# The node normalisation of a graph layer: bias folded into the mean, one statistics operation for each window of 128 nodes, ScalarE normalises, products follow each group

## The diff under test

- The bias `b2` no longer is added to `Z` in a pass; it goes into the row that is subtracted as the mean (`shift`). A pass by `dinv` is left ahead of the column sums. After the shift the rows of the last window that hold no node are set to zero.
- The squares are taken for two windows at once, in four buffers instead of two, with the sums in one matmul of 512 columns for each pair.
- `beta` is added to the groups of `x` (four buffers instead of two) instead of to `Z`; three of these seven passes stand ahead of the shift, one behind it, three in the loop.
- Row means, the subtraction of them, the rows' squares on ScalarE and the row scaling on VectorE are gone. VectorE takes `bn_stats` of each window (count, mean and summed squared deviation, for even and odd elements), combines the two halves for a group, and forms `rstd` and `less` = -mean * rstd.
- ScalarE normalises each window in place: `Identity` with scale `rstd` and bias `less`, after the store of `x2` for that group.
- Transposes and products of a pair of windows follow its normalisation, with no copy by VectorE; the weights are widened to 24 columns (`W_gat` and its products with the attention vectors), so that the 8 attention terms come out of the same matmul. ScalarE copies these out, and the table and `xn` are stored group by group.
- The loops are written out instead of looped on the engines. `Z` and `dinv` are allocated ahead of the tables of the convolutions, which are freed before this stage.

Longer runs of removed lines, which the listing above has, and the declarations are left out.

```diff
@@ -1528,40 +1528,44 @@
 def batch_norm(nc, c, ps, x, b2, gamma, beta, wgat, att_src, att_dst, Z, dinv, x2, xn, table):
     T = 2
+    XG = 4
     groups = GROUPS
+    pairs_of = NW // T
+    per = GW // T
+    assert per * groups == pairs_of
     with ExitStack() as ctx:
         def sb(name, shape):
             return ctx.enter_context(nc.sbuf_tensor("b_" + name, shape, F32))
         def sem(name):
             return c["sems"].enter_context(nc.alloc_semaphore("b_" + name))
         rows = sb("rows", [P, 3, D])
         atts = sb("atts", [P, 2, HG])
-        mean = sb("mean", [P, D])
...
         zt = sb("zt", [P, 2, KC, T, P])
-        prod = sb("prod", [P, NW, HG])
         heads = sb("heads", [P, NW, ROW])
...
         s_st2 = [sem(f"st2_{g}") for g in range(groups)]
         with nc.Block() as block:
             @block.sync
@@ -1571,153 +1575,192 @@
                 for n, v in enumerate((att_src, att_dst)):
                     sp.dma_start(atts[:, n, :], v.rearrange("(a h) e -> a (h e)", a=1).to_broadcast([P, HG])).then_inc(s_w, 16)
                 sp.dma_start(wg[:, :, :], wgat.rearrange("(k p) f -> p k f", p=P)).then_inc(s_w, 16)
                 sp.wait_ge(s_xpad, 1)
                 def load(g):
                     n = GW if g < groups - 1 else GW - 1
-                    sp.dma_start(xg[:, g % 2, 0:n, :], node_rows(x, g * GW, n)).then_inc(s_x[g % 2], 16)
+                    sp.dma_start(xg[:, g % XG, 0:n, :], node_rows(x, g * GW, n)).then_inc(s_x[g % XG], 16)
                     if g == groups - 1:
...
+                        sp.dma_start(xg[0:LASTROWS, g % XG, n, :], x[(NW - 1) * P:N, :]).then_inc(s_x[g % XG], 16)
+                for g in range(XG):
+                    load(g)
+                def store_norm(g):
+                    sp.wait_ge(s_norm, (g + 1) * per)
+                    sp.dma_start(node_rows(xn, g * GW, GW), group(Z, g)).then_inc(s_out, 16)
+                def store_heads(g):
+                    sp.wait_ge(s_h, (g + 1) * per)
+                    sp.dma_start(node_rows(table, g * GW, GW), group(heads, g)).then_inc(s_out, 16)
                 for g in range(groups):
                     sp.wait_ge(s_x2, g + 1)
                     sp.dma_start(node_rows(x2, g * GW, GW), group(Z, g)).then_inc(s_st2[g], 16)
...
+                    if g + XG < groups:
+                        load(g + XG)
+                    if g >= 1:
+                        store_norm(g - 1)
+                    if g >= 2:
+                        store_heads(g - 2)
+                store_heads(groups - 2)
+                store_norm(groups - 1)
+                store_heads(groups - 1)
+                sp.wait_ge(s_out, 32 * groups)
             @block.vector
             def _(dve):
                 me = Steps(dve, s_dve)
-                nc.vector.memset(xg[:, (groups - 1) % 2, GW - 1, :], 0.0).then_inc(s_xpad, 1)
+                v = nc.vector
+                def spread(row):
+                    return row[:, None, :].to_broadcast([P, GW, D])
+                def with_beta(g):
+                    dve.wait_ge(s_x[g % XG], 16 * (g // XG + 1 + (g == groups - 1)))
+                    me.did(v.tensor_tensor(xg[:, g % XG, :, :], xg[:, g % XG, :, :], spread(rows[:, 2, :]), ALU.add))
+                def take_stats(g):
+                    at = slice(g * GW, (g + 1) * GW)
+                    dve.wait_ge(s_x2, g + 1)
+                    for w in range(g * GW, (g + 1) * GW):
+                        me.did(v.bn_stats(halves_of[:, w, :], Z[:, w, :]))
+                    me.settle()
+                    me.did(v.tensor_tensor(mid2[:, at], halves_of[:, at, 1], halves_of[:, at, 4], ALU.add))
+                    me.did(v.tensor_tensor(gap[:, at], halves_of[:, at, 1], halves_of[:, at, 4], ALU.subtract))
+                    me.link(v.tensor_tensor(rstd[:, at], halves_of[:, at, 2], halves_of[:, at, 5], ALU.add))
+                    me.did(v.scalar_tensor_tensor(gap[:, at], gap[:, at], 0.25, gap[:, at], ALU.mult, ALU.mult))
+                    me.link(v.tensor_scalar(rstd[:, at], rstd[:, at], 1.0 / D, EPS, ALU.mult, ALU.add))
+                    me.link(v.tensor_tensor(rstd[:, at], rstd[:, at], gap[:, at], ALU.add))
+                    dve.sem_inc(s_ask)
+                def take_scales(g):
+                    at = slice(g * GW, (g + 1) * GW)
+                    w, r, i = rstd[:, at], root[:, at], inv[:, at]
+                    dve.wait_ge(s_root, g + 2)
+                    me.link(v.reciprocal(i, r))
+                    me.link(v.tensor_tensor(r, i, i, ALU.mult))
+                    me.link(v.tensor_tensor(r, r, w, ALU.mult))
+                    me.link(v.tensor_scalar(r, r, -0.5, 1.5, ALU.mult, ALU.add))
+                    me.link(v.tensor_tensor(w, r, i, ALU.mult))
+                    me.link(v.scalar_tensor_tensor(less[:, at], mid2[:, at], -0.5, w, ALU.mult, ALU.mult))
+                    dve.sem_inc(s_n)
+                v.memset(xg[:, (groups - 1) % XG, GW - 1, :], 0.0).then_inc(s_xpad, 1)
+                for g in range(groups):
+                    v.tensor_tensor(group(Z, g), group(Z, g), group(dinv, g)[:, :, None].to_broadcast([P, GW, D]),
+                                    ALU.mult).then_inc(s_y, 1)
                 dve.wait_ge(s_w, 16 * 6)
+                me.did(v.tensor_reduce(real[:, :], c["ident"][:, 0:LASTROWS], AX.X, ALU.add))
+                me.did(v.tensor_copy(wide[:, :, 0:HG], wg[:, :, :]))
+                for n in range(2):
+                    me.link(v.tensor_tensor(weighed[:, :, :], wg[:, :, :], atts[:, n:n + 1, :].to_broadcast([P, KC, HG]), ALU.mult))
+                    me.link(v.tensor_reduce(wide[:, :, HG + n * HEADS:HG + (n + 1) * HEADS],
+                                            weighed[:, :, :].rearrange("p k (h e) -> p k h e", e=NE), AX.X, ALU.add))
+                dve.sem_inc(s_wide)
+                for g in range(XG - 1):
+                    with_beta(g)
+                dve.wait_ge(s_cs, 1)
+                me.link(v.scalar_tensor_tensor(shift[:, :], total[:, 0, 0:D], 1.0 / N, rows[:, 0, :], ALU.mult, ALU.add))
+                me.link(v.tensor_tensor(shift[:, :], rows[:, 0, :], shift[:, :], ALU.subtract))
                 for g in range(groups):
...
+                    m = v.tensor_tensor(group(Z, g), group(Z, g), spread(shift), ALU.add)
+                    if g == groups - 1:
+                        me.link(m)
+                        m = v.tensor_scalar(Z[:, NW - 1, :], Z[:, NW - 1, :], real[:, 0:1], None, ALU.mult)
+                    m.then_inc(s_d, 1)
+                with_beta(XG - 1)
+                dve.wait_ge(s_hsq, pairs_of)
+                me.link(v.tensor_copy(scale[:, :], total[:, 1, 0:D]))
+                me.link(v.tensor_tensor(scale[:, :], scale[:, :], total[:, 1, D:2 * D], ALU.add))
+                me.link(v.tensor_scalar(scale[:, :], scale[:, :], 1.0 / N, EPS, ALU.mult, ALU.add))
+                inverse_root(nc, dve, me, scale[:, :], root[:, :], inv[:, :], s_ask, s_root, 1)
+                me.link(v.tensor_tensor(scale[:, :], scale[:, :], rows[:, 1, :], ALU.mult))
                 for g in range(groups):
...
+                    if g >= XG:
+                        with_beta(g)
+                    me.link(v.tensor_tensor(group(Z, g), group(Z, g), spread(scale), ALU.mult))
+                    v.tensor_tensor(group(Z, g), group(Z, g), xg[:, g % XG, :, :], ALU.add).then_inc(s_x2, 1)
                     if g:
...
+                        take_scales(g - 1)
+                    take_stats(g)
+                take_scales(groups - 1)
             @block.scalar
             def _(act):
...
+                for k in range(pairs_of):
+                    act.wait_ge(s_d, k // per + 1)
+                    if k >= 4:
+                        act.wait_ge(s_hsq, k - 3)
+                    nc.scalar.activation(sq[:, k % 4, :, :], Z[:, k * T:(k + 1) * T, :], ACT.Square).then_inc(s_sq, 1)
                 take_root(nc, act, scale[:, :], root[:, :], s_ask, s_root, 1)
...
+                def normalise(k):
+                    for w in range(k * T, (k + 1) * T):
+                        m = nc.scalar.activation(Z[:, w, :], Z[:, w, :], ACT.Identity, bias=less[:, w:w + 1], scale=rstd[:, w:w + 1])
+                    m.then_inc(s_norm, 1)
+                def copy_turned(k):
                     act.wait_ge(s_tp, k + 1)
-                    if not first:
+                    if k >= 2:
                         act.wait_ge(s_hp, k - 1)
-                    nc.scalar.copy(zt[:, s, :, :, :], tp[:, s, :, :, :]).then_inc(s_zt, 1)
-                pairs(act, NW // T, copy)
+                    nc.scalar.copy(zt[:, k % 2, :, :, :], tp[:, k % 2, :, :, :]).then_inc(s_zt, 1)
+                def copy_heads(k):
+                    act.wait_ge(s_hp, k + 1)
+                    nc.scalar.copy(heads[:, k * T:(k + 1) * T, :], hp[:, k % 2, :, :]).then_inc(s_h, 1)
+                for k in range(pairs_of):
+                    g = k // per
```

(150 more changed lines are left out.)

## What the kernel has to compute

```python
h = segment_sum(msg, dst, N) + b2                              # msg holds the factor dinv[src] * dinv[dst]
mean = h.mean(0); var = ((h - mean) ** 2).mean(0)              # per column, over the nodes
x2 = x + gamma * (h - mean) * rsqrt(var + 1e-5) + beta
xn = (x2 - x2.mean(-1)) / sqrt(x2.var(-1) + 1e-5)              # per node
heads = xn @ W_gat                                             # 256 -> 16 (4 heads x 4)
a_src = (heads.reshape(N, 4, 4) * att_src).sum(-1)             # 4 per node; a_dst likewise
# attention and experts on xn, heads, a_src, a_dst; the result is added to x2
```

## The kernel as it stood

| what | value |
|---|---|
| median of three runs | 6892.45 us (6889.54 to 6893.43) |
| the profiled execution, its own time | 6892.8 us |
| its span in the profile | 6891.1 us |
| first instruction of the stage, next stage's first | 4668.80 us, 5128.63 us |
| busy over the whole span | PE 61%, DVE 51%, ACT 9%, POOL 66% |

### Its profile

One profiled execution on the slowest core, in us unless ns is written; L12 is line 12 of the kernel. 1 busy time (PEld: TensorE's weight loads), 2 busy tenths in 40 slices (PEclk: granted clock), 3 DMA queues, 4 the chain that ended last, 5 costly groups with the idle time before them and its releaser, 6 DMA issues. The chain is left out here.

```text
span 6891.1 us, 60643 instructions
## 1 busy us (share of the span) xinstructions
PE 4184.5 (61%) x15985; PEld 3244.6 (47%) x15985; DVE 3490.6 (51%) x6702; ACT 606.0 (9%) x1648; POOL 4530.6 (66%) x4693
## 2 busy tenths in 40 slices
PE   0255555555655585655555565656079999999800
PEld 0133334343433364444444444444078888888700
DVE  4566555555554465555555555555921222222249
ACT  1000000000000010000000000002212222222200
POOL 5677777777777707777777777770017777777750
PEclk9988787878777787777777877778559999999955
DMA  3333333333333323333333333331522222222256
GB/s 102 116 101 103 103 104 103 104 103 104 104 109 105 105 92 105 105 105 105 105 105 105 105 105 105 105 105 30 190 52 56 63 63 75 66 70 63 67 201 262
DMA packets 372516, 701.92 MB, mean 102 GB/s; under 512 B 99930, under 2 KB 235334, under 8 KB 370950
## 3 DMA queue, kind: packets, MB, share of 16 engines
q0 software_dynamic: 202848, 456.45, 23.4%
q1 hardware_dynamic: 154334, 215.11, 9.4%
q10 hardware_dynamic: 15208, 28.99, 1.1%
HBM read 569.07 MB, written 132.75 MB: 102 GB/s over the span
## 5 line engine op out<-in xcount | busy, mean ns | idle before, releaser
L963 POOL DMA_INDIRECT v_got<-rows,v_ring x1664 | 1572.8, 945 | 660.9 <-issue 494.9
L1112 POOL DMA_INDIRECT u_got<-rows,u_ring x1664 | 1610.4, 968 | 506.7 <-issue 488.1
L1333 PE MATMUL ps<-u_got,u_hot 128*128 128x256 f32 x3328 | 1171.4, 514 | 935.4 <-issue 690.6
L1033 PE MATMUL ps<-v_got,v_hot 128*128 128x256 f32 x3328 | 1175.2, 515 | 849.7 <-DMA v_got<-rows,v_ring 652.0
L1333 PEld LDWEIGHTS ps<-u_got,u_hot 128*128 128x128 f32 x3328 | 819.6, 258 | 1282.5 <-issue 877.9
L1033 PEld LDWEIGHTS ps<-v_got,v_hot 128*128 128x128 f32 x3328 | 807.4, 254 | 1138.5 <-DVE Z L1003 948.9
L1807 POOL DMA_INDIRECT a_got<-rows,ffn_idx x1122 | 1081.0, 963 | 342.0 <-issue 342.0
L1144 DVE TENSOR_TENSOR Z<-Z,ps 128x256 f32 x1664 | 699.1, 420 | 939.0 <-PE ps L1333 757.0
L1003 DVE TENSOR_TENSOR Z<-Z,ps 128x256 f32 x1664 | 699.5, 420 | 856.4 <-PE ps L1033 673.4
L1910 PE MATMUL ps<-a_xt,a_w 128*128 128x256 f32 x3136 | 703.5, 380 | 9.2 <-DMA a_b2r<-in_L_ffn_b 9.2
L1921 PE MATMUL ps<-a_w,a_hid 128*128 128x256 f32 x3136 | 700.8, 379 | 0.0
(11 more groups left out here) (366 smaller groups left out, 2804.9 us busy)
## 6 DMA issues: line engine op xcount, KB each, us to landing
made<-a_y SPq DMA_DIRECT2D x49, 1024.0 KB, 4.6
g_y<-made SPq DMA_DIRECT2D x49, 1024.0 KB, 7.9
u_got<-rows,u_ring POOLq DMA_INDIRECT x1664, 2.7
v_got<-rows,v_ring POOLq DMA_INDIRECT x1664, 2.7
a_got<-rows,ffn_idx POOLq DMA_INDIRECT x1122
places<-a_rows ACTq DMA_DIRECT2D x11, 1224.0 KB, 5.7
rows<-Z SPq DMA_DIRECT2D x7, 1792.0 KB, 12.2
rows<-Z SPq DMA_DIRECT2D x49, 256.0 KB, 2.2
```

The source lines that it names most:

```text
L963: nc.gpsimd.indirect_dma_start(out=got[:, s, j, :], out_offset=None, in_=table, in_offset=bass.IndirectOffsetOnAxis(ap=ring[:, s, j:j + 1] ...
L1033: m = nc.tensor.matmul(part[:, s % 2, j, :], hot[:, s % 4, j, :], got[:, s, j, :], start=True, stop=True)
L1112: nc.gpsimd.indirect_dma_start(out=got[:, s, j, :], out_offset=None, in_=table, in_offset=bass.IndirectOffsetOnAxis(ap=ring[:, s, j:j + 1] ...
L1333: m = nc.tensor.matmul(part[:, k % 2, j, :], hot[:, k % 4, j, :], got[:, s, j, :], start=True, stop=True)
```

## On the chip

Change in run time: -2.9%.

| what | before | after |
|---|---|---|
| median device time | 6892.94 us (6889.54 to 6894.25) | 6693.6 us (6690.63 to 6696.88) |
| ratio after to before | | 0.9712, 95% interval 0.9695 to 0.9728 |
| span of the profiled execution | 6891.1 us | 6690.3 us |
| the stage, first instruction to the next stage's first | 459.84 us | 260.60 us |

A forecast was written before the change was run, and what follows sets the result against it. VectorE was taken to bound the stage's first two thirds, with TensorE a separate phase behind. Minus 18, minus 20, plus 1, minus 144 and minus 11 sum to minus 192; with 15 given back, 6715 us, range 6692 to 6745.

The forecast's parts named there:

- the column sums: Column sums after the barrier: they lose VectorE as their pace and end about 50 us after it instead of 68, minus 18.
- The squares: Squares in pairs of windows from four buffers: about 51 us instead of 71, minus 20.
- the end of the stage: Attention terms, four passes of 1.8 us, and most of 13.6 us from table's store to next stage go: minus 11.
- The forecast of faster: Whole kernel: 6715 us, with chances 0.95 faster, 0.02 the same, 0.03 slower.
- the loop at 150 us: From the scale on: TensorE's 121 us start about 24 us in, beside VectorE; about 150 us instead of 294, minus 144.
- The series that it feared: Loop: store, ScalarE and TensorE one after the other, about 400 us; kernel about 6950 us; chance of slower 0.03.
- the give-back: Loop: ScalarE takes a group's root only after the group before, so VectorE and ScalarE wait for each other: plus 15 us.
- Single prices: Loop, per group: 14 statistics operations at 0.4 us each on VectorE, 14 normalisations at 0.4 us on ScalarE.

## Review

### Why the prediction was right, and where it missed

**The main cause.** The transposes and products of the nodes, 121 us of TensorE, ran behind all VectorE work before the change and run beside it afterwards. With everything else as in the changed kernel but the products put back behind the normalisation, the loop took 245.0 instead of 152.3 us (the stage 355.3 instead of 260.6 us): 93 of the 199.2 us that the stage lost. Another 49 us of the loop come from the passes taken off VectorE (row means, their subtraction and the row scaling at about 27 us each, and four of seven beta passes moved ahead of the loop, against 32.7 us of statistics and their small operations). The column sums gave 20.0, the squares 21.2 and the end of the stage 17.0 us.

**The forecast of faster, in direction and mechanism, held.** It named the serial phase of TensorE behind VectorE's passes as the thing that goes, and put the loop at 150 us instead of 294; it took 152.3. It rested on TensorE's 121 us starting after about 24 us (the first transpose started 23.9 us in) and running beside VectorE's work. The series that it feared, in which the wait for each store of `x2` puts VectorE, ScalarE and TensorE one after the other for about 400 us, did not come: the three were busy for 316 us in all within the 152. The time, 6693.6 us, lies 21 us under the 6715 us forecast and only 1.6 us inside the range: the give-back (15 us), the end of the stage (6 us) and the column sums (2 us) all erred to the same side.

**That VectorE keeps up is ScalarE's doing.** With VectorE normalising each group itself, the loop took 201.8 instead of 152.3 us and the stage 51.4 us more, although the products still followed each group. The groups then came 23 to 28 us apart, more than the 17.2 us that TensorE needs for one (seven pairs of windows of 2.45 us), so TensorE waited for VectorE.

**The step that failed: 15 us given back for waits.** The prediction reasoned that ScalarE takes a group's root only after the group before, so that VectorE and ScalarE would wait for each other, and added 15 us. The waits are there: VectorE stood 15.2 us for roots, ScalarE 20.0 us for row scales. But they fell on engines that were ahead, and the loop was 2 us longer than its estimate. At the border of a group TensorE still has the products of the pair before, so its own gap is 0.45 us, or 1.3 us where VectorE has a beta pass: 5.3 us at the six borders, which the step from 24 + 121 = 145 us to "about 150" already held. The timeline of the changed kernel shows it at the last group, around the root:

```profile
4901.54 0.22 ACT L160 ACTIVATE b_root<-b_rstd 128x14 f32<-128x14 f32 x1
4901.91 1.83 PEld L1756 LDWEIGHTS ps<-b_wide,b_zt 128*128 128x128 f32 x8
4902.12 1.74 PE L1756 MATMUL ps<-b_wide,b_zt 128*128 128x24 f32 x8
4904.17 0.56 ACT L1708 COPY b_zt<-ps 128x512 f32<-128x512 f32 x1
4904.31 0.72 PEld L1747 LDWEIGHTS ps<-ident,Z 128*128 128x128 f32 x4 [0.57 <-ACT Z L1701]
4904.31 1.12 PE L1747 MATMUL ps<-ident,Z 128*128 128x128 f32 x4 [0.45 <-ACT Z L1701]
```

A wait should have been charged only to the engine that sets the pace.

**A term that was too small: the end of the stage.** It was put at minus 11 us, though what it was made of, four passes of 1.8 us and most of 13.6 us, already comes to 14 us or more; it gave minus 17.0. From the last product's copy to the next stage there were 21.0 us before: 7.4 us of attention terms and 13.7 us from the issue of the table's store. After the change the last store carries one group, 168 KB instead of 1176 KB, and the next stage starts 4.0 us behind its issue. The copy of the last products before, from which the 21.0 us run:

```profile
5107.43 0.19 DVE L1650 COPY b_heads<-ps 128x32 f32<-128x32 f32 x1 [1.51 <-PE ps L1717]
```

**The column sums (minus 18 predicted, minus 20.0 measured)** had nearly the right size, but only part of the reason was named, that VectorE no longer sets their pace. Once begun they took 8.5 us less: 6.1 us of waits between the groups are gone, and TensorE's busy time fell from 46.5 to 44.2 us, at a granted clock of 0.93 instead of 0.85. The other 11.6 us come from an earlier start: VectorE has one pass instead of two ahead of them (3.9 us), and its first pass no longer waits 7.5 us for the loads of weights and rows, since that wait now stands behind the passes by `dinv`. The split is read from the timelines and no run separates it; two lines of before, one of after:

```profile
4676.58 3.89 DVE L1606 TENSOR_TENSOR Z<-Z,dinv 128x3584 f32<-128x3584 f32 x1 [7.51 <-DMA b_wg<-in_L_ffn_W_gat]
...
4684.45 14.96 PE L1688 MATMUL ps<-Z,ones 128*128 128x256 f32 x56 [18.58 <-DVE Z L1607]
```

```profile
4672.14 44.22 PE L1734 MATMUL ps<-Z,ones 128*128 128x256 f32 x196 [7.10 <-DVE Z L1650]
```

**The squares (minus 20 predicted, minus 21.2 measured)** had the right size; the prediction gave pairs and four buffers together as the reason, and only the buffers count. With single windows in four buffers the stretch took 51.0 us, in two buffers 68.8 us. The prediction also said that VectorE bounds the first two thirds of the stage; in this stretch it did not, being busy for 26.7 of 71.0 us before.

**Single prices.** Each statistics operation was put at 0.4 us: 14 of them take 4.67 us, 0.33 each back to back. The normalisation was put at 0.4 us as well and takes 0.50 (two windows in 1.09 us, 595 ns for one by itself), which ScalarE had room for. The Trainium skill, page "ScalarE: Activation LUTs", section "What ACT_TABLE_LOAD costs", prices an activation with immediate operands at 186 ns plus 0.833 ns an element and each per-partition operand at 93 ns more; that is about 585 ns here (an estimate for 256 elements and two such operands), and the trace agrees with 595.

**TensorE as the pace, but only just.** With half of the products left out the stage lost 13.0 us, far from the 41.7 us by which TensorE's busy time fell: VectorE's work, 14.9 us for a group and 18.7 us with a beta pass, took over. More speed here would need both engines shortened.

### What to carry to other kernels

Look for two engines that are busy in turns over the same tiles: here TensorE's 121 us of transposes and products had only to follow each group instead of all groups. The Trainium skill, page "Perfetto Trace Analysis", section "Optimization Strategy", advises interleaving regimes in which different engines are the most contended; the run with the products put back behind agrees, with 93 us in the loop. Before counting on it, add up every engine's work for one tile, charge waits only to the engine with the largest sum, and try more than two buffers between a producer and a consumer that hand them over (here four instead of two saved 18 us).

### What the runs showed of the hardware that was not expected

TensorE's granted clock stayed at 0.50, the lower of its levels (1.2 GHz), over the whole loop of the changed kernel, though the profile counts TensorE busy for 122 of 152 us, and for 118.5 of 125 us once the products had begun. It had waited 29.7 us before the first transpose. With the products put back behind the normalisation it was the same, with TensorE busy for 120.7 of 124.0 us. In the column sums and the squares, ahead of that pause, it was granted 0.93. The Trainium skill, page "TensorE: Matmul & The Clock Gate", section "Part 1: The HAM clock gate (the "warmup" mystery)", says that activity releases the throttle; with busy time as the profile counts it, that did not happen in this loop, and the measurement decides. Why it stayed there was not tried.

Seven square roots among 98 `Identity` activations and the copies brought no table load into the stage; the first one that the trace shows behind it is the next stage's (1.28 us).
